# Attention with a fused LayerNorm: GpSimd adds the channel halves before the statistics, and the later steps of a chunk move by one or two slots

## The edit

GpSimd adds the two halves of t, and later the two halves of the squares, and TensorE takes one product for the mean and one for the mean square. In the output stage the product of the squares goes from f = 0 to f = 1, ScalarE's square of the mean from f = 1 to f = 2, the square root from f = 2 to f = 3, and the output projection from f = 1 to f = 3. VectorE weighs the next chunk ahead of centring.

```diff
--- before.py
+++ after.py
@@ -849,9 +849,12 @@
         self.t, self.xn, self.avg, self.eps = t, xn, avg, eps
         self.mean, self.mean_sq = banks[:, 0, 0:CT], banks[:, 1, 0:CT]
         self.sq = [sb(f"lsq{k}", [P, CH, CT]) for k in range(2)]
+        self.both = [sb(f"lboth{k}", [P, CT]) for k in range(2)]
         self.m2 = [sb(f"lm2{k}", [P, CT]) for k in range(2)]
         self.var = [sb(f"lvar{k}", [P, CT]) for k in range(2)]
         self.s_sq_done = sem("s_sq_done")
+        self.s_both = sem("s_both")
+        self.s_sq_both = sem("s_sq_both")
         self.s_stat = sem("s_stat")
         self.s_m2_done = sem("s_m2_done")
         self.s_var_done = sem("s_var_done")
@@ -873,15 +876,22 @@
         self.until(act, self.s_stat, n, c, 1)
         act.activation(self.sq[c % 2][:], self.t[:, :, self.ch(c)], ACT.Square).then_inc(self.s_sq_done, 1)
 
-    def stats(self, pe, n, c):
+    def add_halves(self, pool, n, c):
+        self.until(pool, self.s_stat, n, c, 1)
+        pool.tensor_tensor(self.both[c % 2][:], self.t[:, 0, self.ch(c)], self.t[:, 1, self.ch(c)], ALU.add).then_inc(self.s_both, 1)
+        pool.wait_ge(self.s_sq_done, n * NCT + c + 1)
+        q = self.sq[c % 2]
+        pool.tensor_tensor(q[:, 0], q[:, 0], q[:, 1], ALU.add).then_inc(self.s_sq_both, 1)
+
+    def stats_mean(self, pe, n, c):
+        self.until(pe, self.s_cent, n, c, 0)
+        pe.wait_ge(self.s_both, n * NCT + c + 1)
+        pe.matmul(self.mean, self.avg[:], self.both[c % 2][:], start=True, stop=True)
+
+    def stats_sq(self, pe, n, c):
         self.until(pe, self.s_var_done, n, c, 0)
-        self.until(pe, self.s_cent, n, c, 0)
-        for k in range(CH):
-            pe.matmul(self.mean, self.avg[:], self.t[:, k, self.ch(c)], start=(k == 0), stop=(k == CH - 1))
-        pe.wait_ge(self.s_sq_done, n * NCT + c + 1)
-        for k in range(CH):
-            mm = pe.matmul(self.mean_sq, self.avg[:], self.sq[c % 2][:, k, :], start=(k == 0), stop=(k == CH - 1))
-        mm.then_inc(self.s_stat, 1)
+        pe.wait_ge(self.s_sq_both, n * NCT + c + 1)
+        pe.matmul(self.mean_sq, self.avg[:], self.sq[c % 2][:, 0, :], start=True, stop=True).then_inc(self.s_stat, 1)
 
     def mean2(self, act, n, c):
         act.wait_ge(self.s_stat, n * NCT + c + 1)
@@ -1037,6 +1047,20 @@
             for k in range(2):
                 pool.memset(phk[k][:, :, FONE:FONE + 1], 1.0).then_inc(ready0, 1)
                 pool.memset(phk[k][:, :, FONE + 1:NFK], 0.0).then_inc(ready0, 1)
+
+            def add_halves(n, c):
+                pool.wait_ge(tsum, n * NCT + c + 1)
+                norm.add_halves(pool, n, c)
+
+            for c in range(EARLY):
+                add_halves(0, c)
+            with pool.Fori(0, B - 1) as b:
+                add_halves(b, EARLY)
+                add_halves(b, EARLY + 1)
+                for c in range(EARLY):
+                    add_halves(b + 1, c)
+            add_halves(B - 1, EARLY)
+            add_halves(B - 1, EARLY + 1)
         NW_IN = 16 * 11
 
         @block.sync
@@ -1169,9 +1193,9 @@
                             act.activation(rd[c % 2][:], ps[:, 5, 0:CT], ACT.Identity, bias=nkeys[:]).then_inc(den_done, 1)
                         if beside and f == 0:
                             square(b + 1, c - 2)
-                        if beside and f == 1:
+                        if beside and f == 2:
                             norm.mean2(act, b + 1, c - 2)
-                        if beside and f == 2:
+                        if beside and f == 3:
                             norm.std(act, b + 1, c - 2)
 
             act.wait_ge(ready0, 1)
@@ -1298,10 +1322,10 @@
                         residual(b + 1, c - 2)
                     v.wait_ge(den_done, n + 1)
                     v.reciprocal(rd[c % 2][:], rd[c % 2][:]).then_inc(rd_done, 1)
+                    if c + 1 < NCT:
+                        weigh(c + 1)
                     if beside:
                         norm.center(v, b + 1, c - 2)
-                    if c + 1 < NCT:
-                        weigh(c + 1)
                     if beside:
                         norm.scale(v, b + 1, c - 2)
                     if hg == 1 and c >= 1:
@@ -1342,8 +1366,8 @@
         @block.tensor
         def _(pe):
             def stats(n, c):
-                pe.wait_ge(tsum, n * NCT + c + 1)
-                norm.stats(pe, n, c)
+                norm.stats_mean(pe, n, c)
+                norm.stats_sq(pe, n, c)
 
             def project_out(b, c):
                 pe.wait_ge(att, b * HG * NCT + NCT + c + 1)
@@ -1454,12 +1478,14 @@
                     mm.then_inc(o_mm, 1)
                     if hg == 1 and more and c >= 2 and f == 0:
                         pe.wait_ge(t2_done, b * NCT * CH + (c - 1) * CH)
-                        stats(b + 1, c - 2)
+                        norm.stats_mean(pe, b + 1, c - 2)
                     if f == 1 and c + 1 < NCT:
                         gram_q(c + 1)
                     if f == 3 and c + 1 < NCT:
                         denominators(c + 1)
-                    if hg == 1 and f == 1 and c >= 1:
+                    if hg == 1 and more and c >= 2 and f == 1:
+                        norm.stats_sq(pe, b + 1, c - 2)
+                    if hg == 1 and f == 3 and c >= 1:
                         if more and c >= 2:
                             pe.wait_ge(norm.s_cent, (b + 1) * NCT + c - 1)
                         project_out(b, c - 1)
```

## What the kernel has to compute

```python
# x: (4, 256, 56, 56); tokens t: (4, 3136, 256)
x = x + conv_layer(group_norm(x))
t = to_tokens(x)

def _ln_t(v, eps=1e-5):
    m = jnp.mean(v, axis=-1, keepdims=True)
    s = jnp.var(v, axis=-1, keepdims=True)
    return (v - m) / jnp.sqrt(s + eps)

# attention, 8 heads of 32
scores = jnp.einsum('bnhd,bmhd->bhnm', q, k) * scale
p = jnp.square(scores + 5.0)
attn = p / jnp.sum(p, axis=-1, keepdims=True)
out = jnp.einsum('bhnm,bmhd->bnhd', attn, v) @ proj_w.T + proj_b

t = t + attention(_ln_t(t))
t = t + routed_ffn(_ln_t(t))
```

## Baseline

| | before |
|---|---|
| median of 3 runs | 4295.81 us (4293.78 to 4296.41) |
| profiled execution: its own time | 4299.16 us |
| profiled execution: span | 4297.2 us |
| PE (TensorE products) busy | 3661.1 us, 85% |
| DVE (VectorE) busy | 2944.5 us, 69% |
| ACT (ScalarE) busy | 2273.6 us, 53% |
| POOL (GpSimd) busy | 1640.3 us, 38% |

### Profiler output for the unedited kernel

One profiled execution on the slowest core, in us unless ns is written; L12 is line 12 of the kernel. 1 busy time (PEld: TensorE's weight loads), 2 busy tenths in 40 slices (PEclk: granted clock), 3 DMA queues, 4 the chain that ended last, 5 costly groups with the idle time before them and its releaser, 6 DMA issues. The chain is left out here.

```text
span 4297.2 us, 64475 instructions
## 1 busy us (share of the span) xinstructions
PE 3661.1 (85%) x24130; PEld 2336.7 (54%) x24130; DVE 2944.5 (69%) x2731; ACT 2273.6 (53%) x3314; POOL 1640.3 (38%) x729
## 2 busy tenths in 40 slices
PE   5779899989899988998589888898889898549997
PEld 1257778777777777777243333434243433237775
DVE  6258888888888888888676575757476846455522
ACT  1366667666667666663245545463736364434320
POOL 1248877778877777876000000000000000042442
PEclk9899999999999999999799999999999999769998
DMA  5500101110101110100301110111011110233554
GB/s 199 158 32 32 40 17 41 36 41 32 40 17 41 41 36 32 40 12 18 99 2 24 65 50 1 54 44 41 1 54 61 23 23 14 83 104 119 159 167 139
DMA packets 120242, 239.73 MB, mean 56 GB/s; under 512 B 22286, under 2 KB 84798, under 8 KB 116834
## 3 DMA queue, kind: packets, MB, share of 16 engines
q1 hardware_dynamic: 108098, 203.99, 14.9%
q0 software_dynamic: 11376, 31.05, 2.4%
q10 hardware_dynamic: 432, 0.20, 0.0%
HBM read 136.30 MB, written 79.62 MB: 50 GB/s over the span
## 5 line engine op out<-in xcount | busy, mean ns | idle before, releaser
L712 DVE TENSOR_TENSOR prod<-ps,win 128x1792 f32<-128x1792 f32 x630 | 1241.2, 2017 | 155.9 <-PE ps L783 112.9
L783 PE MATMUL ps<-ident,prod 128*128 128x128 f32 x8820 | 1092.4, 280 | 165.8 <-DVE prod L712 149.7
L783 PEld LDWEIGHTS ps<-ident,prod 128*128 128x128 f32 x8820 | 1027.5, 144 | 309.0 <-DVE prod L712 170.2
L1681 POOL MEMSET ones<- 128x128 f32 x1 | 0.2, 204 | 1656.7 <-POOLq L925 1656.7
L1160 ACT ACTIVATE phq<-ps 128x896 f32<-128x896 f32 x448 | 384.4, 917 | 200.5 <-PE ps L1421 199.6
L1256 DVE TENSOR_TENSOR phk<-kv 128x2048 f32<-128x2048 f32 (+1 forms) x200 | 455.9, 2282 | 0.4
L468 POOL TENSOR_TENSOR y<-a1w,x2w 128x1568 f32<-128x1568 f32 x98 | 320.6, 3271 | 323.7 <-PE ps L763 305.9
L611 ACT ACTIVATE ps<-lg 128x448 f32<-128x448 f32 (+1 forms) x322 | 315.1, 981 | 239.4 <-DVE prod L712 239.4
L632 ACT ACTIVATE lg<-ps,par 128x392 f32<-128x392 f32 x392 | 390.2, 995 | 32.9 <-PE ps L770 31.7
L625 ACT ACTIVATE y<-ps,u2c,s2c 128x392 f32<-128x392 f32 x392 | 265.9, 678 | 220.3 <-PE ps L763 218.1
L762 PE MATMUL ps<-y,cw1bd 128*128 128x392 f32 x784 | 329.0, 501 | 36.1 <-ACT y L618 28.5
(11 more groups left out here) (265 smaller groups left out, 5268.1 us busy)
## 6 DMA issues: line engine op xcount, KB each, us to landing
win<-planes SPq DMA_DIRECT2D x14, 2480.0 KB, 8.6
qst<-qsp SPq DMA_DIRECT2D x96, 196.0 KB, 4.5
planes<-stage SPq DMA_DIRECT2D x7, 1984.0 KB, 7.0
xs<-in_x SPq DMA_DIRECT2D x8, 1568.0 KB, 21.1
conv_dram<-osb SPq DMA_DIRECT2D x14, 896.0 KB, 4.6
t<-in_x SPq DMA_DIRECT2D x28, 448.0 KB, 4.3
xn<-conv_dram SPq DMA_DIRECT2D x28, 448.0 KB, 6.6
t_dram<-tout SPq DMA_DIRECT2D x28, 448.0 KB, 2.9
```

What stands on the lines that cost most here:

```text
L712: v.tensor_tensor(prod[b.buf(t)][:].rearrange("p (s h w) -> p s h w", h=RW, w=W), w, xw, ALU.mult).then_inc(prod_ready, 1)
L783: mm = pe.matmul(acc[:, at:at + P], x[:, at:at + P], ident[:], start=(t == 0 and k % 4 == 0), stop=(t == NU - 1), is_transpose=True, skip_ ...
```

## Expected

In the output stage TensorE was nearly full, with the projection-join-store-reload-residual loop setting the same pace. Three batches cost +34 us, less 8 in query stages and 5 at the start: +21 us, 4316 us, range 4296 to 4338.

## Measured

New time over old: 1.0131, so slower.

The changed kernel takes 4352.65 us (median of 6 runs, 4348.99 to 4362.47), the kernel before 4296.11 us in the same series. The ratio is 1.0131 (95% interval 1.0117 to 1.0145): 56.5 us slower. The forecast was 4316 us, so its direction holds and its size does not; the time lies 14.7 us above the range.

A forecast was written before the change was run, and what follows sets the result against it.

The forecast's parts named there:

- the chain: Output stage, batches 0 to 2: later projection delays join, reload and next residual, +2.15 us for each of four turns.
- the late first reload: Output stage, three batches: the first chunk's reload of t comes about 3.1 us late in each.
- first five chunks of batch 0: Start of the kernel: two products fewer per chunk give back some 5 us.
- the gain of two products instead of four is small: Query stage some 2 us, 8 us over four batches, and start some 5 us; in the loop GpSimd's first add takes 1.0.
- the step that priced a turn at full clock: Output stage: a turn summed with products at full-clock durations, next residual at 19.7 us, +2.15 us a turn.
- the end of the stage: End of the output stage, three batches: the last chunk wins 0.4 us each time.
- The forecast's strongest rival: Output stage: reload lands before TensorE wants it, no turn lengthens, about 4261 us; faster by over 0.2% had chance 0.15.

## Review

### Why the prediction was right in direction and too small in size

**The main cause** of the 56.5 us is the output projection's move from step f = 1 to f = 3. With this one line changed in the kernel before, and nothing else, it took 4362.57 us, 67 us more. The projection releases the join, the join the store and the reload of t, and the residual add of that chunk, in the next turn, needs the reload. These adds waited 6.6 us in all for the load of t before and 47.7 us after. With the reload replaced by a bare signal, the changed kernel took 4275.54 us, its turns 16.80 instead of 21.98 us. The longer wait costs in two ways. The chain itself is less than half of the 56.5 us; 31.6 us are the low clock at which TensorE works after the wait, measured by a run that held the clock up.

**Where the 60.3 us between the two profiled spans lie**, read from the residual adds (a turn is the time from one to the next in the output stage):

| stretch | expected | measured |
|---|---|---|
| 12 turns, lengthened chain | +25.8 | +27.1 |
| 12 turns, low clock | 0 | +24.9 |
| last residual of the output stage to that of chunk 5 (3 times) | -1.2 | +4.1 |
| chunk-5 residuals through the query and key stages to the next output stage, with the late first reload (4 times, the last only to chunk 6) | +1.3 | +4.7 |
| first five chunks of batch 0 | -5 | -5.0 |
| ahead of the first residual (+5.1) and behind the last one (-0.6) | 0 | +4.5 |

The first two rows split the +52.0 us of the turns (263.74 against 211.72 us) by a changed kernel with seven needless products in TensorE's idle stretch, which kept its clock up (238.85 us). All rows are differences between two single executions. Ahead of the first residual the two kernels do the same, so that the +5.1 us there are scatter; the medians are 56.5 us apart.

**Right: the chain.** The forecast added up a turn from the places of the residual, the denominators, the projection and the reload, and got 2.15 us more per turn. With the clock held at its upper level by filler products the turn grew by 2.26 us; with the projection's move alone, the four turns that kept the full clock grew by 2.4 us. Counted from the residual's end, the forecast had the denominators at 9.2 us, the projection's end at 13.2, the join's at 14.0 and the next residual's at 19.7; a turn with filler products has them at 9.44, 13.47, 14.19 and 20.07 us. That it came so close is in part luck. By the forecast's own terms the denominators would stand at 12.6 - 3.2 - 0.4 = 9.0 us, not 9.2, and 3.0 us of products against 1.0 for the add and 0.75 for the mean win 1.25 us, not 0.8: together 8.5 us, and a turn longer by 1.45 us instead of 2.15. With the filler the next selection started 1.04 us earlier than before (2.12 against 3.16 us after the residual's end), and the removed 0.4 us wait won nothing: the next product stood 0.86 us behind the start of the one ahead of it, where it had stood 0.85.

**Right: the gain of two products instead of four is small.** It was put at about 13 us outside the loop, and at next to nothing in it, because the first GpSimd add (taken as 1.0 us, 1.13 us measured) stands on the path. With all shifts taken back the halves gave 4294.38 us, no measurable difference. There TensorE issued 1.5 us less in a turn and waited 1.64 us for GpSimd, where it had waited 0.37 us. Outside the loop the single executions bear the 13 us out: at the start 5.0 us were won in the changed kernel and 5.4 with the shifts taken back (5 forecast), and in the query and key stages 9.0 us with the shifts taken back (8 forecast). But there four of the twelve turns, at a granted clock of 0.91, cost 6.0 us again, and the median shows none of the gain. The Trainium skill, page "GPSIMD Engine Reference", section "Elementwise — side-by-side cycle accounting", gives about 2.6 cycles an element for a two-input add at 1.2 GHz. By that the 448 columns are an estimated 0.97 us without the fixed share, and the trace's 1.13 us agrees. For the operation of 1568 columns from which the forecast scaled, the same figure gives an estimated 3.40 us; the trace has 2.97 us, and there the measurement decides.

**Wrong: the step that priced a turn at full clock.** The forecast saw that TensorE would stand still for the reload and counted that time, but let all products behind it run at the old durations. The trace shows otherwise. In a turn read from the trace TensorE, idle for 3.9 us, comes back at the 1.2 GHz level (a granted clock of 0.50 for the next 5.6 us): the mean's product takes 1.86 us, against 1.02 us in the run with filler products, the selection behind it 1.70 against 1.08. Over a turn the granted clock is 0.88 on average instead of 1.00. That slow work lies in the chain to the next projection, so each turn pays for it. Seven needless products in the idle stretch kept the clock at 1.00 and took the kernel from 4352.65 to 4321.1 us. So 31.6 us of the slowdown are the clock, nearly all of the 36.7 us by which 4316 us fell short. The Trainium skill, page "TensorE: Matmul & The Clock Gate", section "What's actually happening", says that "the default state is throttled, and activity releases the throttle". The trace agrees: the kernel with the filler differs from the changed one only in TensorE's activity, and its granted clock is 1.00 in every turn.

**Wrong in size: the end of the stage.** From the last residual of an output stage to that of chunk 5 the forecast had 0.4 us won each time, 1.2 us over three; it measured 4.1 us lost. With the clock held up by the filler the same three stretches take 61.47 us, against 65.12 before and 69.19 after. So the chain won 3.65 us there, more than forecast, and the clock took 7.7 us: the same term that was missing in the turns.

**Wrong in size: the late first reload.** The forecast had the first chunk's reload 3.1 us late in each of three batches. With the reload replaced by a signal the three stretches from a chunk-5 residual to the next output stage are 14.44 us shorter than in the changed kernel (932.99 against 947.43 us), 4.8 us a batch. Against the kernel before, the same row without that delay is 9.76 us shorter; the difference is the +4.7 us, where +1.3 was expected.

**The forecast's strongest rival**, that the reload lands in time and the time falls to 4261 us, did not come about. The changed kernel without the reload shows part of it: 4275.54 us and turns of 16.80 us, against 4295.38 and 17.64 us before. Whether the saved products or the missing loads bring these 20 us is not shown, as the kernel before was not run without its reload.

### What to carry to other kernels

Before a step is moved back in a software pipeline, follow what it releases, here a join, a store, and the load that refills the buffer it frees. If that chain is already as long as the turn, each microsecond of delay beyond its slack is paid in every turn, although the engine that looked full has less to do. And when a forecast makes TensorE wait for microseconds in every turn, price the products after the wait at the lower clock too: here the clock cost 2.08 us a turn, nearly as much as the longer chain itself, 2.26 us. Handing work to an idle engine gains nothing in a loop where that engine's instruction, with its hand-over, takes as long on the path as the work that it saves.

### What the runs showed of the hardware

- More work made the kernel faster. Seven products of 320 columns in TensorE's wait in each turn, whose result is overwritten, took 31.6 us off; the granted clock of a turn went from 0.88 to 1.00.
- The longer TensorE was idle ahead of the mean's product, the more of the turns had a low clock. Of twelve turns each: idle for at most 0.64 us (the kernel before) or 0.9 us (the changed kernel without the reload), none had a granted clock below 1.00. Idle for 0.9 to 1.6 us (GpSimd's adds, every shift taken back), four had 0.91, after 1.47 to 1.60 us, and took 18.9 to 19.4 us, while five others with the same idle stretches took 17.6 to 17.7 us at 1.00. Idle for 2.7 to 2.9 us (the projection's move alone), eight had 0.85 to 0.92. Idle for 3.9 to 4.1 us (the changed kernel), all twelve had 0.84 to 0.92. What decides between two turns with the same idle stretch is open.
- An add of two 128x448 float32 halves on GpSimd took 1.13 us, 2.5 ns a column. Two-input operations of 1568 columns in the convolution stage took 3546 ns (an add) and 2969 ns (a subtraction), 2.3 and 1.9 ns a column. Scaled to 448 columns they give 1.01 and 0.85 us, so which row an estimate starts from matters as much as the fixed share of a short instruction, which no run here separates.
